# Key-tile additions for the softmax row sums: from GpSimd to VectorE

### Which function is being tuned?

```python
xn = layernorm(x)
q, k, v = rope(xn @ Wq.T), rope(xn @ Wk.T), xn @ Wv.T          # 16 heads of 32
attn = softmax(where(causal, -inf, q @ k.T / sqrt(32))) @ v    # row sums of exp are the divisor
out = x + attn @ Wo.T + routed_experts(xn) + (silu(xn @ sg) * (xn @ su)) @ sd
```

### What was edited?

`key_sums` moves, with its operations and its semaphores as they were, from GpSimd's program to VectorE's. In GpSimd's step it followed each `causal`. In VectorE's step the first piece (a copy) comes after the heads are scaled, the second (two additions) after the expert gate and before `ye`, and the third (one addition) in the next step between the first peaks and the first rotary products.

```diff
 GpSimd:
                 for u in range(UN):
                     causal(i, g, u)
-                    key_sums(i, g, u)
 VectorE:
+            def key_sums(i, g, u):
+                n = NG * i + g
+                if u == 0:
+                    dve.wait_ge(sum_done, START + n)
+                    dve.wait_ge(masked, START + NT * n + 1)
+                    nc.vector.tensor_copy(acc[:, :, 0:P], prob[:, :, KOFF[0]:KOFF[0] + P]).then_inc(acc_done, 1)
+                elif u == 1:
+                    dve.wait_ge(masked, START + NT * n + 3)
+                    nc.vector.tensor_tensor(acc[:, :, P:S], prob[:, :, KOFF[0] + P:KOFF[0] + S],
+                                            prob[:, :, KOFF[1]:KOFF[1] + S - P], ALU.add).then_inc(acc_done, 1)
+                    dve.wait_ge(acc_done, START + NT * n + 2)
+                    nc.vector.tensor_tensor(acc[:, :, 3 * P:S], acc[:, :, 3 * P:S],
+                                            prob[:, :, KOFF[3]:KOFF[3] + P], ALU.add).then_inc(acc_done, 1)
+                else:
+                    dve.wait_ge(masked, START + NT * n + 4)
+                    dve.wait_ge(acc_done, START + NT * n + 3)
+                    nc.vector.tensor_tensor(acc[:, :, 2 * P:S], acc[:, :, 2 * P:S],
+                                            prob[:, :, KOFF[2]:KOFF[2] + 2 * P], ALU.add).then_inc(acc_done, 1)
...
                 peaks(i, g, 0)
+                if has_before(i, g):
+                    key_sums(i, g - 1, 2)
                 if has_after(i, g):
                     rope_products(i, g, 0)
...
                     heads_inverse(i, g)
                     heads_out(i, g)
+                key_sums(i, g, 0)
                 if g == 2 and not is_last(i):
                     x_low(i + 1)
                 if has_after(i, g):
                     expert_gate(i, g + 1)
+                key_sums(i, g, 1)
                 expert_out(i, g)
...
             all_steps(step, dve)
+            key_sums(B, -1, 2)
             heads_inverse(B, 0)
             heads_out(B, 0)
```

More of the change, by code:

```diff
@@ L900, in causal @@
                                             pattern=[[0, GH], [1, P]], channel_multiplier=-1).then_inc(masked, 1)
[L902 to L921, removed]
             def step(i, g):
```

### What did one profiled run look like?

The page is one execution under the profiler, slowest core; times in us unless marked ns, Lnnn a source line. Parts: engine busy times, 40 slices in busy tenths (PEclk is TensorE's granted clock), DMA queues, the critical chain, the costliest instruction groups (busy, mean ns, idle before and its releaser), DMA issues.

```text
span 1456.9 us, 25295 instructions
## 1 busy us (share of the span) xinstructions
PE 1332.6 (91%) x8424; PEld 822.4 (56%) x8424; DVE 889.4 (61%) x2658; ACT 367.1 (25%) x745; POOL 709.3 (49%) x923
## 2 busy tenths in 40 slices
PE   5998989957999999999999999999999999999984
PEld 4777777744544655555556455654655555556433
DVE  5777777653476557646755675476557746755651
ACT  3212121201232222222322232232222222322230
POOL 0355454551455445545445554556445545545453
PEclk9999999978999999999999999999999999999977
DMA  6232323054566565546455555666565546455512
GB/s 202 92 128 89 125 87 116 30 210 128 179 200 188 168 153 183 179 145 171 147 181 153 166 189 175 163 177 203 163 156 180 180 145 171 148 154 153 157 52 37
DMA packets 142542, 219.38 MB, mean 151 GB/s; under 512 B 21120, under 2 KB 88448, under 8 KB 142416
## 3 DMA queue, kind: packets, MB, share of 16 engines
q1 hardware_dynamic: 125872, 192.29, 39.0%
q0 software_dynamic: 16576, 25.74, 11.5%
HBM read 184.30 MB, written 33.98 MB: 150 GB/s over the span
## 4 chain that ended last, share of the span: by engine, by line
PE 58%; DVE 9%; issue 7%; ACT 3%; DMA 1%; POOL 1%; DVEq 0%; ACTq 0%; POOLq 0%
PE ring L56 17%; PE ring L1295 6%; PE ring L1266 6%; PE ea L1213 6%; PE eb L1213 5%; PE ring L1230 4%; PE ring L1280 4%; PE o_bank L1325 3%; PE ring L1335 2%; DVE o_f L1137 2%; PE ring L1301 2%; DVE peak L1117 2%; ACT shift_t L1033 1%; PE ring L1241 1%; DVE ring L1117 1%
## 5 line engine op out<-in xcount | busy, mean ns | idle before, releaser
L848 POOL TENSOR_TENSOR pool_idle<-pool_zero 128x1 f32<-128x1 f32 x320 | 66.1, 207 | 531.2 <-ACT prob L1008 141.4
L1117 DVE CUSTOM_DVE_ANT_0 ring<-ring,mask 128x384 f32<-128x384 f32 (+3 forms) x512 | 234.5, 519 | 51.3 <-issue 50.4
L1137 DVE RECIPROCAL o_f<-ring 128x512 f32<-128x512 f32 x32 | 107.4, 3357 | 222.8 <-PE ring L1335 222.8
L1008 ACT ACTIVATE prob<-ring 128x512 f32<-128x512 f32 (+1 forms) x384 | 170.9, 534 | 125.3 <-PE ring L1301 125.3
L76 POOL DMA_INDIRECT slots<-entry,row_u x128 | 135.9, 1062 | 37.3 <-issue 37.0
L1295 PE MATMUL ring<-qk 32*128 32x512 f32 (+3 forms) x1024 | 122.5, 480 | 11.5 <-ACT shift_t L1033 10.9
L56 PE MATMUL ring<-xo_h,w_h 128*128 128x512 f32 x256 | 113.7, 444 | 20.6 <-DVE ye L1077 17.3
L912 POOL TENSOR_TENSOR acc<-prob 128x1536 f32<-128x1536 f32 x32 | 122.6, 3832 | 2.7
L1280 PE MATMUL ring<-qk 32*128 32x512 f32 (+3 forms) x1024 | 104.0, 470 | 9.1 <-issue 7.6
L1213 PE MATMUL ea<-wgu,xeT 128*64 128x384 f32 x512 | 109.5, 507 | 0.7 <-ACT xeT L960 0.7
L56 PE MATMUL ring<-xo_l,w_h 128*128 128x512 f32 x256 | 106.7, 417 | 0.0
(11 more groups left out here) (167 smaller groups left out, 2596.6 us busy)
## 6 DMA issues: line engine op xcount, KB each, us to landing
wgu<-in_w_gate SPq DMA_DIRECT2D x128, 384.0 KB, 4.5
wgu<-in_w_up SPq DMA_DIRECT2D x128, 384.0 KB, 5.0
wdn<-in_w_down SPq DMA_DIRECT2D x64, 768.0 KB, 6.1
x_in<-in_x SPq DMA_DIRECT2D x8, 1024.0 KB, 6.1
xn_rows<-xn SPq DMA_DIRECT2D x8, 1024.0 KB, 4.5
out_rows<-y_out SPq DMA_DIRECT2D x32, 256.0 KB, 2.0
x_rows<-xn_rows SPq DMA_DIRECT2D x8, 1024.0 KB, 9.9
out_rows<-wo_out POOLq DMA_DIRECT2D x32, 256.0 KB, 4.2
```

Of the source, the lines that this page charges most:

```text
L1008: nc.scalar.activation(prob[:, h, KOFF[first]:KOFF[first] + width], bank_of("t", g, u, h)[:, 0:width], ACT.Exp, scale=SCALE)\
L1117: last = nc.vector.tensor_tensor_reduce(out=part, in0=part, in1=mask[:, S - width:S], scale=1.0, scalar=-3e38, op0=ALU.add, op1=ALU.max, a ...
L1137: nc.vector.reciprocal(o_f[:], bank_of("sum", g, tail=is_tail(i))[:]).then_inc(o_inv, 1)
```

### How fast was the old version?

| | us |
|---|---|
| time, median of 3 runs (lowest, highest) | 1454.88 (1449.25, 1459.88) |
| the profiled execution: its own time | 1458.47 |
| the profiled execution: span | 1456.9 |
| busy: TensorE matmul | 1332.6 (91%) |
| busy: VectorE | 889.4 (61%) |
| busy: ScalarE | 367.1 (25%) |
| busy: GpSimd | 709.3 (49%) |
| GpSimd's key-tile additions: L912 / L920, 32 times each | 122.6 / 76.0 |
| VectorE idle before the reciprocal, L1137 (until TensorE's sums) | 222.8 |
| projections L56 waiting for ye, L1077, 8 times | 17.3 |

### Did it help?

The edit cost 2.9% of the run time.

The changed kernel takes 1499.06 us (median of 4 runs, 1494.51 to 1504.42) against 1457.38 us (4 runs) for the kernel before on the same chip: ratio 1.0289, 95% interval 1.0254 to 1.0325. It is 42 us slower. The profiled execution after has an own time of 1504.42 us and a span of 1502.8 us, 45.9 us above the span before.

The account below looks back on a forecast made before the run. TensorE was taken to set stage two's time; 2.3 us for each of 8 sequences (18 in all), less 1.4 at the end, summed to +17, taken as +15: 1470 us, range 1457 to 1481.

Parts of the forecast that it names:

- after g = 3, +0.2 us: Step end before ye: 3.0 us added, against 1.12 us idle and 1.7 us of slack on TensorE, leaves +0.2 us.
- After g = 0, +0.7 us: Step end before ye: an earlier wait hides the copy, 1.60 us idle covers part of the rest, leaving +0.7 us.
- After g = 1, -0.2 us: Step end before ye: 3.2 us back from VectorE's locked-out subtraction against 3.0 us added, so -0.2 us.
- After g = 2, +1.6 us: VectorE is the chain: +0.8 us before ye after 2.20 us idle, +0.8 from the third piece before a rope product.
- At the end, -1.4 us: Very end of the kernel: the last masking no longer stands behind GpSimd's additions, giving back 1.4 us, no more.
- +2.3 us a sequence: Sum of the four step-end terms in stage two, for each of 8 sequences, 18 us in all.

### Why the prediction failed

The forecast was 1470 us (1457 to 1481), slower by 15; the kernel took 1499 us, slower by 42.

Below, a stretch is the time from VectorE's reciprocal in one step to that in the next; "after g = 3" is the one from g = 3 to g = 0 of the next sequence.

**The main cause.** The two additions that VectorE now does in front of `ye`, 2.6 to 2.9 us a step, make TensorE wait for the PSUM bank that `ye` frees. With all additions cut to one column, at the same number of instructions, the kernel took 1448.5 us; with only these two at full length 1494.4; with everything 1499.1. So they cost some 46 us (43 by the ratios to the kernel before on the same chip) and the rest of the additions 5. With VectorE's loop written out, cutting all additions to one column was worth even more, 70 us (1497.7 to 1427.4). Taking the additions away from GpSimd gives back about 30: with short additions and no loop, the stretch from g = 1 to 2 took 26.5 us instead of 30.2, eight times. A second cause can do part of the same damage alone: with the longer loop body VectorE stands about 5 us, with nothing to wait for, at each of the five turns of its loop. It cost 21 us when the additions were short (1448.5 us with the loop, 1427.4 with VectorE's program written out; 14 between the profiled executions), 23 us in the kernel before with 33 idle memsets added, and 1.4 us beside the full additions (1499.1 and 1497.7). So -30, +21 and +51 make up the 42 us, but the parts hide each other: with the work in place, taking the standing away wins next to nothing.

**The step that failed: after g = 3, +0.2 us.** I took 1.12 us of VectorE's idle time and 1.7 us of slack on TensorE and found the additions covered. The stretch grew by 5.1 us on average, 35.5 of the 46 us of the span. Three things were missing in it. First, the slack was that of the wrong reader: I had taken the projection as the next user of ye's bank, but at the start of g = 0 the ring of five banks skips two places, and the third head's scores, which run ahead of the projection, use it. In the kernel before these scores began 0.2 to 0.8 us after `ye` was written at the turns and at once (0.05 us) at the loop's entry and exit, so the slack was that and not 1.7 us; in the trace after, they wait 1.68 us for `ye` at the loop's entry and exit and 0.4 to 0.8 at four of the five turns. Second, the clock: behind the wait at the entry the granted clock was 0.50 and the twelve products of the projection took 5.42 us instead of 2.99; over all seven stretches I estimate 16 of the 35.5 us as lost clock, from granted clocks of 0.92 to 0.96 instead of 1.00. These two make up the 3.3 us by which the stretch is longer than before at the entry and exit of the loop (38.5 against 35.2 us) when VectorE's program is written out without one. Third, the standing at the loop turn, which at the five turns brings the stretch from 39.7 to 41.2 us: the peaks come late, and the second group of scores waits for the banks that they free, 1.95 us at the first turn, where the stretch took 42.8 us though the projection ran at full speed.

**After g = 0, +0.7 us:** measured +1.1, with the right mechanism (it grew by 1.2 with the copy and the third piece cut to one column), but slightly small, since the two additions take 2.9 us there and not 2.4: GpSimd's masking began 0.03 us ahead of its second addition, which took 1.14 us instead of 0.69. **After g = 1, -0.2 us:** that GpSimd's addition locked out a subtraction of VectorE, and that the 3.2 us it won back would pay for 3.0 added. Measured -1.1: taking the additions away gave back 3.7 us, the additions on VectorE cost 2.6 of them. The lock between the two engines was real (3.93 us before, 0.69 after), and the gap it caused had also cost clock: the twelve products behind it took 4.4 to 4.6 us before in all eight, after the change in three of eight. **After g = 2, +1.6 us**, half of it for the additions in front of `ye` and half for the third piece: measured +1.4, near by luck. With the third piece and the copy cut to one column the stretch grew by 1.5 us all the same, so the third piece's half does not show; in five of the six middle sequences the growth was 1.0, and the last sequence, which grew by 2.8, brought up the mean. **At the end, -1.4 us**, for the last masking, which no longer stands behind GpSimd's additions: measured -2.1, of which 1.4 lie between the last two reciprocals. Of the sum, +2.3 us a sequence, all terms but one were right to within 1 us, and that one was short by 4.9 us, seven times.

On the lock, the Trainium skill, "SBUF — State Buffer", section "SBUF: two separate sides", says that a VectorE operation with two SBUF inputs and a GpSimd operation that reads SBUF take the shared port pair for a whole instruction and that the loser is fully blocked. The trace agrees: 3.93 us beside an addition of 3.44 us that began 0.06 us earlier; and after the change VectorE's own addition of 512 columns took 1.14 us in each of the 16 steps in which a masking of 0.63 us began 0.03 us ahead of it, and 0.69 in the 16 others.

On the standing, the Trainium skill, "Runtime: NRT & Kernel Launch", section "Instruction fetch mechanics", says that a taken branch to a place outside the current two pages of instructions forces a fetch before execution goes on. The runs agree as far as they go: 22 packets on the instruction queue with 0.8 to 1.4 us at a turn, 46 to 48 packets with 3.4 to 6.2 us, and 33 or 34 packets with no standing where VectorE's program was written out. That the 359 instructions of a round before fit into such pages, and the 395 of after do not, was not tried.

### What carries over to other kernels?

An operation may be moved into an engine's idle time only if the idle time stands in front of everything that the bottleneck engine waits for, and the slack must be taken from the true next user of each buffer, place by place round the ring: here one step in four had another user. Price a wait of TensorE with the slower products behind it, not only with its own length. When an engine's loop body grows, look at the first instruction after each turn; and test a suspected cost both alone and on top of the other, since here costs of 21 us (the loop turn) and 70 us (the additions), each measured alone, were only 72 us together.

### What did the runs show of the hardware?

- An engine's instruction stream has a price that no row of its work shows: 33 memsets a sequence, of 0.06 us each and in idle time, made the kernel 23 us slower, through 3.4 to 5.5 us of standing at each turn of the loop.
- Moving one piece of 2.4 us from in front of `ye` to behind it cost 34 us more, with the standing at the turn and the piece then both in front of the peaks.
- The same key-tile additions took GpSimd 3.8 (1536 wide) and 2.4 us (1024 wide) on average and VectorE 1.8 and 1.2. The lock between the two engines stays, with the roles of the operations changed: GpSimd's masking of 0.63 us, begun 0.03 us ahead, made VectorE's addition of 512 columns take 1.14 us instead of 0.69, in 16 steps of 32.
- TensorE's clock falls move as the gaps move. Four stretches in the kernel with 33 memsets were 1.7 us longer at a place where nothing had been changed, each with a part at a granted clock of 0.50 in it.
- TensorE stands at the turn of its own loop too: 0.7 to 1.2 us in the kernel before, and once 3.2 us in the kernel with one-column additions, in a stretch that took 5 us more than its neighbours.
